# Graph attention with layer norm on one core: TensorE's scores in whole units, its value steps in threes

## What was changed

TensorE's program no longer puts one score group ahead of every value step. At every third value step it makes the three score groups of a whole unit, and then come three value steps. The constant for the lead goes from 38 to 36 groups, so that it is a whole number of units; after each burst the scores are 39 groups ahead.

```diff
-    LEAD = 38
+    LEAD = 36
...
             for s in range(ALL_STEPS):
-                if s + LEAD < ALL_GROUPS:
-                    scores(s + LEAD)
+
+                if s % GROUPS == 0 and s + LEAD < ALL_GROUPS:
+                    for r in range(s + LEAD, s + LEAD + GROUPS):
+                        scores(r)
                 sum_values(s)
                 if s % STEPS == 3 and s > STEPS:
                     turn_back(s // STEPS - 1)
```

## The program it belongs to

```python
# x (6144,128), adj (6144,6144) int32, input (6144,128), weight (128,128); TEMPERATURE = 0.07
anchor_adj = jnp.einsum('md,de,ne->mn', x, weight, input)
scores = jnp.where(adj > 0, anchor_adj, NEG_PAD)
atten = jax.nn.softmax(scores / TEMPERATURE, axis=1)
y = x + atten @ input
return (y - y.mean(-1, keepdims=True)) / jnp.sqrt(y.var(-1, keepdims=True) + 1e-5)
```

## The kernel as it stood

| | before |
|---|---|
| median of 3 runs | 940.85 us (939.61 to 941.04) |
| profiled execution: time, span | 941.25 us, 939.4 us |
| TensorE busy, share of the span | 912.0 us, 97% |
| ScalarE, VectorE, GpSimd busy | 802.6, 753.6, 731.7 us |
| share of TensorE in the chain that ended last | 89% |
| TensorE busy in 60 to 200, 200 to 400, 400 to 600 and 600 to 860 us | 139.42 of 140, 200 of 200, 200 of 200, 260 of 260 us |
| granted TensorE clock in those four stretches | 1.00 |
| TensorE busy in 0 to 20, 20 to 40 and 40 to 60 us | 12.99, 20.00, 11.82 us |

### One profiled run, no edit

One profiled execution on the slowest core, in us unless ns is written; L12 is line 12 of the kernel. 1 busy time (PEld: TensorE's weight loads), 2 busy tenths in 40 slices (PEclk: granted clock), 3 DMA queues, 4 the chain that ended last, 5 costly groups with the idle time before them and its releaser, 6 DMA issues.

```text
span 939.4 us, 13384 instructions
## 1 busy us (share of the span) xinstructions
PE 912.0 (97%) x4296; PEld 771.2 (82%) x4296; DVE 753.6 (80%) x918; ACT 802.6 (85%) x884; POOL 731.7 (78%) x880
## 2 busy tenths in 40 slices
PE   7879999999999999999999999999999999999986
PEld 3668888888888888888888888888888888888875
DVE  3797888878878888888788788887887887888883
ACT  3688898898988988989989889889898898898891
POOL 0477878877878788778778787887887787977884
PEclk9989999999999999999999999999999999999998
DMA  8977888888789779878887797797887977978741
GB/s 337 338 189 224 285 240 257 267 248 276 239 257 272 244 229 290 251 244 272 250 276 239 244 274 256 230 287 225 271 266 245 286 233 240 275 238 245 226 111 39
DMA packets 99190, 232.88 MB, mean 248 GB/s; under 512 B 15088, under 2 KB 73008, under 8 KB 99120
## 3 DMA queue, kind: packets, MB, share of 16 engines
q1 hardware_dynamic: 98096, 228.88, 78.6%
q0 software_dynamic: 1024, 3.15, 1.4%
HBM read 163.64 MB, written 3.15 MB: 178 GB/s over the span
## 4 chain that ended last, share of the span: by engine, by line
PE 89%; POOL 3%; DVE 3%; DMA 2%; issue 1%; ACT 1%; SPq 1%; POOLq 0%; DVEq 0%; ACTq 0%
PE sum_ps L331 40%; PE score_ps L308 13%; PE score_ps L306 13%; PE score_ps L307 13%; PE sum_ps L342 2%; PE sum_ps L343 2%; PE sum_ps L344 2%; POOL cols_of L599 2%; DMA ring<-inputs_t_dram 1%; PE sum_ps L288 1%; DVE ring L457 1%; DVE ring L472 1%; POOL cols_of_r L605 1%; ACT ring L395 1%; PE sum_ps L350 1%
## 5 line engine op out<-in xcount | busy, mean ns | idle before, releaser
L599 POOL COPY cols_of<-ring 32x768 f32<-32x768 f32 x664 | 549.7, 828 | 51.3 <-DVE ring L472 12.3
L331 PE MATMUL sum_ps<-cols_of,values 128*128 128x256 f32 x1920 | 490.5, 380 | 0.0
L331 PEld LDWEIGHTS sum_ps<-cols_of,values 128*128 128x128 f32 x1920 | 363.4, 190 | 66.4
L472 DVE STREAM_TRANSPOSE ring<-ring 128x1536 f32<-128x1536 f32 x192 | 339.7, 1770 | 85.8 <-ACT ring L395 85.6
L395 ACT ACTIVATE ring<-ring,exp_bias 128x1536 f32<-128x1536 f32 x192 | 301.9, 1573 | 87.8 <-DVE exp_bias L467 85.4
L457 DVE CUSTOM_DVE_ANT_0 ring<-score_ps,ring 128x1536 f32<-128x1536 f32 x192 | 333.2, 1735 | 39.8 <-PE score_ps L308 25.1
L306 PE MATMUL score_ps<-keys_hi,query_hi 128*128 128x512 f32 x576 | 313.6, 544 | 8.2 <-DVE unit_max L457 8.2
L388 ACT ACTIVATE ring<-ring 128x1536 f32<-128x1536 int32 x192 | 282.6, 1473 | 9.0 <-DMA ring<-adj_dram 8.8
L308 PE MATMUL score_ps<-keys_hi,query_lo_r 128*128 128x512 f32 x576 | 228.4, 396 | 0.0
L307 PE MATMUL score_ps<-keys_lo,query_hi 128*128 128x512 f32 x576 | 227.4, 395 | 0.0
L605 POOL TENSOR_TENSOR cols_of_r<-cols_of,probs_hi 128x512 fp32r<-128x512 f32 x96 | 123.8, 1289 | 114.5 <-ACT probs_hi L421 112.5
(11 more groups left out here) (34 smaller groups left out, 286.8 us busy)
## 6 DMA issues: line engine op xcount, KB each, us to landing
ring<-adj_dram SPq DMA_DIRECT2D x178, 768.0 KB, 5.9
cols_of<-ring SPq DMA_DIRECT2D x663, 96.0 KB, 2.9
ring<-adj_dram SPq DMA_DIRECT2D x7, 1536.0 KB, 18.8
query_lo<-x_t_dram SPq DMA_DIRECT2D x24, 128.0 KB, 6.6
values<-values_dram POOLq DMA_DIRECT2D x16, 192.0 KB, 14.6
x_sb<-x_dram SPq DMA_DIRECT2D x24, 128.0 KB, 6.6
out_dram<-x_sb SPq DMA_DIRECT2D x24, 128.0 KB, 6.4
ring<-inputs_t_dram SPq DMA_DIRECT2D x3, 768.0 KB, 15.6
```

What stands on the lines that cost most here:

```text
L331: last = pe.matmul(to, values_sb[:, k % CHUNKS, b, :], probs, start=first, stop=end)
L472: nc.vector.transpose(unit(g), unit(g)).then_inc(blocks_turned, 1)
L599: last = nc.gpsimd.tensor_copy(turned(k, a, c), quadrant(k, a, c))
```

## Timing with the edit

New time over old: 1.0100, so slower.

| | before | after |
|---|---|---|
| median | 940.54 us of 4 runs (939.61 to 941.04) | 949.42 us of 4 runs (947.49 to 951.25) |
| ratio to before | | 1.0100, 95% interval 1.0085 to 1.0115 |
| profiled execution: time, span | 941.25 us, 939.4 us | 948.96 us, 947.2 us |
| TensorE busy, whole span | 912.0 us | 912.0 us |
| TensorE in the chain that ended last | 89% | 69% |

The change made the kernel 1.0% slower, 8.9 us by the medians. TensorE's busy time is the same; the span is 7.8 us longer.

The account below looks back on a forecast made before the run. TensorE was taken to set the pace, busy 799.4 of 800 us. Saving 0.04 and losing 0.01 us per unit made 5.4 us over 180 units, cut to 3.5: from 940.85 to about 937.5 us, range 933.5 to 942.0.

Parts of the forecast that it names:

- asked for about 1.4 us earlier: Third value step of each half chunk: requested two score groups sooner, about 1.4 us; cost up to 1.4 us once.
- the one wait of 0.6 us for GpSimd: TensorE's only listed wait between 60 and 860 us, 0.6 us; taken to show only the first chunk is tight.
- Fewer switches between scores and values: TensorE's order: one pair of switches per unit in place of three; 5.4 us over 180 units, taken as 3.5 us.
- differences of 0.02 and 0.01 us between rounded rows: TensorE, per unit: paired value steps 0.02 us shorter than two single ones, nine score matmuls 0.01 us longer than three threes.
- way to a slower kernel, 944 us: If 0.02 us is rounding: 940.85 + 1.8 + 1.4, about 944 us; slower by over 0.2% had chance 0.13.
- burst loss of 0.01 us per unit: TensorE's nine score matmuls in a row: 2.05 us, 0.01 us over three times 0.68; 1.8 us in the slower case.

## Afterwards

### Why the prediction was wrong

**The main cause.** The prediction had the kernel faster, 937.5 us; it took 949.42 us. The last value step of a chunk, the split step, needs high parts from ScalarE and low parts from GpSimd. The new order asks for it two score groups earlier, and at the third of the four chunks of every pair of tiles its operands are not ready. TensorE then stops once per pair: its weight loads list 20 waits in 100 to 860 us, of up to 0.84 us and 11.0 us in all, where before had none. The 84 chunks from the fourth to the 88th took 784.75 us in place of 777.00 us, which is 7.75 of the 7.8 us that the span grew by in the traced executions. With the old order put back at that place alone, in 24 of 192 half chunks of three value steps, the kernel took 939.94 us; with the new order at that place alone it took 947.30 us (before beside them: 940.06 us).

**The step that failed.** The prediction saw that the step is asked for about 1.4 us earlier, which is right: 1.39 us in the trace. It then said that the one wait of 0.6 us for GpSimd showed that only the first chunk is tight, so that the earlier demand costs at most 1.4 us once. The trace of before shows that wait at 88.19 us, at the third chunk of the first pair, and not at the first chunk: it stood at the very place that comes back in every pair. Besides, a list of waits tells where slack is gone, not how much is left where nothing waits. Before, the low part of a third chunk ended 0.2 to 1.3 us ahead of TensorE's load in each later pair up to 870 us, 0.60 us in one that was followed, with no wait listed. Asking 1.39 us earlier used that up in each pair, not once. At the other three chunks it ended at least 1.46 us ahead, and none of them waited after the change in 100 to 860 us.

**Why that place.** The softmax needs the maximum of the whole row. At the end of each pair's scores, ScalarE stands idle until VectorE has masked the last unit, and in ScalarE's order the high part for an older chunk comes behind two exponentials, a mask and two moves of the new pair. So a value step of one pair hangs on the last score of another, by a chain of 11.3 us that is as long before as after. With the high part put ahead of one exponential the chain was 1.6 us shorter, in the pair that was followed, and the kernel took 939.36 us with TensorE's new order untouched. With that new order and one unit more of lead, three score groups, it took 939.54 us.

**The gain.** Fewer switches between scores and values were to save 3.5 us, from differences of 0.02 and 0.01 us between rounded rows, times 180 units. The size was about six times too large: over the same 84 chunks, which are 168 units, bursts with the longer lead and without a wait took 776.42 us in place of 777.00 us, 0.6 us less. That is one execution of each, so that the sign of the saving is likely and not sure. None of the kernels in which the waits were taken away is measurably faster than before. A difference as small as the rounding of its rows should have been read over a stretch of many units.

**The other side.** The prediction's way to a slower kernel, 944 us, took that demand as a single 1.4 us too, and its burst loss of 0.01 us per unit does not show: 84 chunks in bursts took no longer than in the old order. It named the right demand and missed that it comes back in every pair.

**What stays open.** The traced execution of the change is 7.7 us slower than that of before, the medians 8.9 us. The executions of one kernel differ by more than that 1.2 us (947.49 to 951.25 us for the change), and it was not followed in the executions that were not traced.

### What to carry to other kernels

An engine that shows no wait may still be fractions of a microsecond from one; before an order is changed, follow the inputs of each step that comes earlier to the end of their producers, in every phase of the outer loop, above all around the point where the whole row is needed. Moving work together on the engine that sets the pace changes when it asks, not only how long it works; here a longer lead, or the producer's own order, paid that back. And a saving of some 0.01 us per unit should not be counted on until a long stretch shows it.

### What the runs showed of the hardware

A wait of nearly the same length had two sequels. In the change, TensorE's weight loads stood 2.49 us before the split step of the third chunk of the first pair (until 86.93 us), and from about 88 to 91 us the granted clock was 0.50, the lower of its two levels (1.2 of 2.4 GHz). That stretch in after (busy us and count of TensorE, of its weight loads, VectorE, ScalarE and GpSimd; granted clock; DMA):

```profile
88.00:91.00 3.00, 3.00 (x8) 2.34 (x8) 2.42 (x3) 2.96 (x5) 2.88 (x4) 0.50 0.57 137
```

Eight matmuls stand there, where the same 3 us had 15 at a clock of 1.00 in the kernel before, which had waited 1.02 us at that step. In the kernel with the new order at the second half of the third chunks alone the weight loads stood 2.36 us at the same place, and the clock stayed at 1.00:

```profile
89.00:91.00 2.00, 2.00 (x10) 1.67 (x10) 2.00 (x4) 1.98 (x2) 1.92 (x3) 1.00 0.64 154
```

So a wait of this length was followed by a fall of the clock in one trace and not in the other; why is open. None of the later waits, of at most 0.84 us, was followed by one in 100 to 860 us, where the granted clock is 1.00.

The cost of the waits lies between the two views of them: 3.0 us by the matmul rows, whose ends are modelled, and 11.0 us by the weight loads, in 100 to 860 us. By the progress of the same weight load from the fourth to the 88th chunk it is 8.33 us, against the kernel with bursts, a longer lead and no wait; that stretch holds one wait more, of 0.52 us.
